# Latent attention's weight products and first keys formed in the cross-attention and router phases, with other load times and another order in the pair loop

**Profile.** One profiled execution on the slowest core, in us unless ns is written; L12 is line 12 of the kernel. 1 busy time (PEld: TensorE's weight loads), 2 busy tenths in 40 slices (PEclk: granted clock), 3 DMA queues, 4 the chain that ended last, 5 costly groups with the idle time before them and its releaser, 6 DMA issues. The chain is left out here.

```text
span 1466.2 us, 24927 instructions
## 1 busy us (share of the span) xinstructions
PE 1262.9 (86%) x9098; PEld 827.3 (56%) x9098; DVE 821.3 (56%) x1815; ACT 542.4 (37%) x1248; POOL 515.0 (35%) x596
## 2 busy tenths in 40 slices
PE   7999999441691787999999893999999999999998
PEld 4967868331351344677777682555555554444477
DVE  5364563546139575767776425466666675643343
ACT  4564635210022576666675321144444452000000
POOL 3453634412543368467567101222222212410000
PEclk9999999755696798999999776799999999999999
DMA  3010000880595202122221201110002003633100
GB/s 127 22 36 14 21 14 0 275 209 18 134 234 191 76 11 31 34 38 38 31 35 25 33 1 33 41 36 26 26 26 71 20 1 102 199 110 115 43 5 25
DMA packets 169047, 92.68 MB, mean 63 GB/s; under 512 B 91440, under 2 KB 161944, under 8 KB 168816
## 3 DMA queue, kind: packets, MB, share of 16 engines
q1 hardware_dynamic: 160784, 74.42, 19.7%
q0 software_dynamic: 4496, 13.33, 3.0%
q10 hardware_dynamic: 3664, 3.55, 0.7%
HBM read 76.82 MB, written 15.79 MB: 63 GB/s over the span
## 5 line engine op out<-in xcount | busy, mean ns | idle before, releaser
L2638 PE MATMUL la_banks<-la_xe,la_f_w 128*128 128x512 f32 x348 | 153.1, 598 | 3.6 <-DVE la_xe L3041 3.6
L1958 DVE SCALAR_TENSOR_TENSOR dh_front<-dh_pj,df_conv,dh_front 128x510 f32<-128x510 f32 x144 | 107.3, 745 | 75.8 <-ACT dh_front L1697 71.9
L3204 POOL TENSOR_TENSOR la_area<-la_area 128x512 f32<-128x512 f32 x48 | 60.0, 1273 | 198.7 <-DVE la_area L2896 196.6
L2638 PEld LDWEIGHTS la_banks<-la_xe,la_f_w 128*128 128x128 f32 x348 | 66.0, 192 | 84.8 <-issue 84.7
L2435 PE MATMUL la_banks<-xT,la_area 128*128 128x512 f32 x192 | 92.4, 616 | 0.6 <-ACT la_area L2755 0.6
L3041 DVE TENSOR_TENSOR la_xe<-xT,la_area 128x1024 f32<-128x1024 f32 x29 | 52.6, 1830 | 59.5 <-PE la_banks L2638 49.8
L337 POOL TENSOR_TENSOR wa_qkT<-wa_t_cos,wa_t_sin 128x512 f32<-128x512 f32 x40 | 50.8, 1270 | 98.7 <-DVE wa_t_sin L312 98.7
L2771 ACT ACTIVATE la_area<-la_banks,la_nmax 128x256 f32<-128x256 f32 x128 | 59.0, 477 | 58.4 <-DVE la_nmax L2905 57.8
L341 POOL TENSOR_TENSOR wa_masked<-wa_probs,const 128x384 f32<-128x384 f32 x64 | 63.6, 1000 | 30.0 <-ACT wa_probs L358 30.0
L2779 ACT COPY la_area<-la_banks 128x512 f32<-128x512 f32 x64 | 37.3, 588 | 86.8 <-PE la_banks L2477 86.8
L3224 POOL TENSOR_TENSOR la_o_rstd<-la_o_var,la_minus_half 128x1 f32<-128x1 f32 x8 | 6.4, 805 | 166.0 <-DVE la_o_var L3103 166.0
(11 more groups left out here) (567 smaller groups left out, 3003.3 us busy)
## 6 DMA issues: line engine op xcount, KB each, us to landing
placed<-mw_rows SPq DMA_DIRECT2D x8, 768.0 KB, 8.1
mw_gu<-in_L_ffn_w_gate SPq DMA_DIRECT2D x16, 384.0 KB
mw_gu<-in_L_ffn_w_up SPq DMA_DIRECT2D x16, 384.0 KB
mw_d<-in_L_ffn_w_down SPq DMA_DIRECT2D x16, 384.0 KB, 9.0
mw_rows<-placed SPq DMA_DIRECT2D x8, 768.0 KB, 5.3
la_area<-w_table POOLq DMA_DIRECT2D x6, 1024.0 KB, 12.6
la_f_w<-in_L_ffn_q_proj SPq DMA_DIRECT2D x32, 128.0 KB, 2.2
la_f_w<-in_L_ffn_k_proj SPq DMA_DIRECT2D x32, 128.0 KB, 2.4
```

The source lines that it names most:

```text
L1958: dve.scalar_tensor_tensor(dst, src[:, :, 0:SEQ - j], conv[:, a, m, D_CONV - 1 - j:D_CONV - j], dst, ALU.mult, ALU.add).then_inc(tapped, 1)
L2638: mm = pe.matmul(acc[c][m], f_w[n % SLOTS][:, m, k, :], xe[(n - U) % RING][:, k, :], start=first and k == 0, stop=last and k == KC - 1)
L3204: pool.tensor_tensor(qrot[:, c, n, :], prod[:, c, 2 * n, :], prod[:, c, 2 * n + 1, :], ALU.add).then_inc(rotated, 1)
```

**Timings so far.**

| what | value |
|---|---|
| time, median of 3 runs | 1469.24 us (1467.6 to 1472.36) |
| the profiled execution | 1467.93 us, span 1466.2 us |
| busy | PE 1262.9 us (86%), DVE 821.3 us, ACT 542.4 us, POOL 515.0 us |
| 300 to 360 us (end of cross attention, router) | PE 23.35 of 60 us, DVE 37.09 us, granted clock 0.56 |
| 900 to 940 us (start of latent attention) | PE 24.96 of 40 us, granted clock 0.62 |
| 1060 to 1100 us (latent pairs) | PE 39.70 of 40 us, DVE 27.80 us, ACT 17.14 us, POOL 8.38 us, granted clock 1.00 |

**Reference program.**

```python
x = layernorm(x + L0_attn(x))            # windowed attention
x = layernorm(x + L0_xattn(x, ctx_512))  # softmax of normed similarities
x = layernorm(x + L0_ffn(x))             # 64 experts, 6 of them a token, one shared expert
x = layernorm(x + L1_attn(x))            # gated delta rule
x = layernorm(x + L1_xattn(x, ctx_512))  # latent attention
x = layernorm(x + L1_ffn(x))             # mixture of attention experts

def L1_xattn(hidden_q, kv_c, Wq, w_kc_q, w_kc_kv, W_qr, W_kr, Wo):
    H, K, D_C, D_CQ, R = (16, 128, 64, 192, 64)
    q_hk = (hidden_q @ Wq.T).reshape(Bv, Sv, H, K)
    q_big = jnp.einsum('bshk,hkq->bshq', q_hk, w_kc_q)
    q_big = _apply_rope(q_big, sin_q, cos_q)
    kv_r = _apply_rope(kv_c, sin_k, cos_k)
    q_r = jnp.einsum('bshq,hqr->bhsr', q_big, W_qr)
    k_r = jnp.einsum('bld,hdr->bhlr', kv_r, W_kr)
    attn = jax.nn.softmax(jnp.einsum('bhsr,bhlr->bhsl', q_r, k_r), axis=-1)
    ctx_c = jnp.einsum('bhsl,bld->bhsd', attn, kv_r)
    ctx_lat = jnp.einsum('bhsd,hkd->bhsk', ctx_c, w_kc_kv)
    return ctx_lat.transpose(0, 2, 1, 3).reshape(Bv, Sv, H * K) @ Wo.T
```

**Patch.** The six weights of a pair are laid side by side on the host (`L1_xattn_pairs`), zero-padded. The context's rotation moves from VectorE at the start of latent attention to GpSimd in the cross attention; its transposes and the first pair's products are formed there too, and stored in DRAM as `latent`. The products of the other seven pairs are formed in the routed experts' phase, between the steps of the router, and stored as `pairs`. Latent attention loads finished products. The loads for cross attention and a part of the experts' (router, shared expert, cleared places, the first two of eight groups) are issued in the windowed attention; the gate and up weights of the other six groups come after the pairs' weights, which use their buffers. TensorE, ScalarE and VectorE go through the pair loop in a new order.

```diff
+                cross.prefetch(sp)
+                ew.prefetch(sp)
 ...
+    def prefetch(self, sp):
+        a = self.a
+        sp.dma_start(self.ctx_sb[:], a["ctxT"]).then_inc(self.kv_loaded, 16)
+        sp.dma_start(self.w_sb[:], a["L0_xattn_W_kT"]).then_inc(self.kv_loaded, 16)
+        sp.dma_start(self.b_sb[:], a["L0_xattn_b_k"].rearrange("(d o) -> d o", o=1)).then_inc(self.kv_loaded, 16)
+        for dst, name in ((self.g_sb, "L0_xattn_ln_gamma"), (self.be_sb, "L0_xattn_ln_beta")):
+            sp.dma_start(dst[:], a[name].rearrange("(o d) -> o d", o=1).to_broadcast([P, DIM])).then_inc(self.affine_loaded, 16)
+        sp.dma_start(self.lw[:], a["L1_xattn_pairs"][0]).then_inc(self.lw_loaded, 16)
 ...
-                sp.dma_start(ctx_sb[:], ctxT).then_inc(kv_loaded, 16)
-                sp.dma_start(w_sb[:], wkT).then_inc(kv_loaded, 16)
-                sp.dma_start(b_sb[:], bk.rearrange("(d o) -> d o", o=1)).then_inc(kv_loaded, 16)
-                sp.dma_start(g_sb[:], gamma.rearrange("(o d) -> o d", o=1).to_broadcast([P, DIM])).then_inc(affine_loaded, 16)
-                sp.dma_start(be_sb[:], beta.rearrange("(o d) -> o d", o=1).to_broadcast([P, DIM])).then_inc(affine_loaded, 16)
-                ew.prefetch(sp)
+                for g in range(M_EARLY, M_RING):
+                    ew.load_down(sp, g)
+                sp.wait_ge(ew.filled, 16 * TILES)
+                for n in range(X_H // 2 - 1):
+                    sp.dma_start(ew.pair_w[n], latent_w[n + 1]).then_inc(ew.pairs_loaded, 16)
+                sp.wait_ge(l_kept, 1)
+                sp.wait_ge(l_copied, 2)
+                sp.dma_start(latent, lo[:]).then_inc(l_stored, 16)
+                sp.wait_ge(l_stored, 16)
 ...
+                pe.wait_ge(l_rot, 2)
+                for t in range(TILES):
+                    mm = pe.transpose(kt[:, 1, CTX * t:CTX * t + CTX], kT[0:CTX, P * t:P * t + P], env.c("ident")[0:CTX, 0:CTX])
+                mm.then_inc(l_turned, 1)
+                pe.wait_ge(lw_loaded, 16)
+                pe.wait_ge(o_copied, 2)
+                for k in range(KC):
 ...
+                mm.then_inc(mo_done, 1)
+                pe.wait_ge(l_copied, 2)
 ...
+                act.wait_ge(l_turned, 1)
+                act.copy(kt2.rearrange("p (t d) -> p t d", d=CTX), kt[:, 1, :].rearrange("p (t d) -> p t d", d=CTX)).then_inc(l_kept, 1)
 ...
+                act.wait_ge(lo_cleared, 1)
+                act.wait_ge(absorbed, 1)
+                act.copy(wabs.rearrange("p (k n) -> p k n", k=KC), kp[:, :, 0:384])
 ...
-                ew.clear_source(pool)
 ...
+                pool.memset(mabs, 0.0).then_inc(lo_cleared, 1)
+                pool.wait_ge(kv_loaded, 48)
+                pool.wait_ge(lo_cleared, 1)
+                H3 = CTX // 2
+                per_batch = lambda x: x.rearrange("p (o t) -> p o t", o=1).to_broadcast([H3, BATCH, SEQ])
+                kr = ctx_sb[:].rearrange("p (b t) -> p b t", t=SEQ)
+                for n, low in enumerate((0, H3)):
+                    pool.tensor_tensor(kr_cos[low:low + H3, :, :], kr[low:low + H3, :, :], per_batch(env.c("k_cos")[low:low + H3, :]), ALU.mult).then_inc(l_prod, 1)
+                    pool.wait_ge(l_prod, 2 * n + 1)
+                    pool.tensor_tensor(kr_sin[H3 - low:2 * H3 - low, :, :], kr[low:low + H3, :, :], per_batch(env.c("k_sin")[low:low + H3, :]), ALU.mult).then_inc(l_prod, 1)
+                    pool.wait_ge(l_prod, 2 * n + 2)
+                for h in range(2):
+                    pool.tensor_tensor(kT[CTX * h:CTX * h + CTX, :].rearrange("p (b t) -> p b t", t=SEQ), kr_cos[:], kr_sin[:], ALU.add).then_inc(l_rot, 1)
+                    pool.wait_ge(l_rot, h + 1)
 ...
-        for g in range(M_RING):
+        for g in range(M_EARLY):
             self.load_gate_up(sp, g)
             self.load_down(sp, g)
 ...
+        OTHERS = X_H // 2 - 1
+        FREED = ((2,), (3,), (4, 5), (6, 7))
         keysT = hp[0:M_E, :, :].rearrange("p a b -> p (a b)")
         with nc.Block() as block:
             @block.sync
             def _(sp):
+                for n in range(OTHERS):
+                    sp.wait_ge(pw_kept, n + 1)
+                    sp.dma_start(pairs[n + 1], pw[n % 2]).then_inc(pw_stored[n % 2], 16)
+                    if n >= 3:
+                        for g in FREED[n - 3]:
+                            ew.load_gate_up(sp, g)
 ...
+                def absorb(n):
+                    w_q, w_kcq, w_qr, w_kr, w_kv, w_o = pair_weights(ew.pair_w[n])
+                    if n == 0:
+                        pe.wait_ge(ew.pairs_loaded, 16 * OTHERS)
+                        pe.wait_ge(s_silu, 2)
+                    else:
+                        pe.wait_ge(wabs_kept, n)
+                    for k in range(KC):
+                        bank = tp[:, k, 0:384].rearrange("p (n c) -> p n c", n=3)
+                        kcq0, kcq1 = (w_kcq[:, h, :].rearrange("p (n c) -> p n c", n=2) for h in range(2))
+                        w0, w1 = w_q[:, 0, P * k:P * k + P], w_q[:, 1, P * k:P * k + P]
+                        pe.matmul(bank[:, 0:2, 0:X_HALF], w0, kcq0, start=True, stop=True)
+                        pe.matmul(bank[:, 0:2, X_HALF:P], w1, kcq1[:, :, 0:32], start=True, stop=True)
+                        mm = pe.matmul(tp[:, k, 256:384].rearrange("p (n c) -> p n c", n=2), w1, kcq1[:, :, 32:X_HALF], start=True, stop=True)
+                    mm.then_inc(wabs_done, 1)
+                    if n == 0:
+                        pe.wait_ge(s_copied, 2)
+                    else:
+                        pe.wait_ge(pw_kept, n)
+                    for m in range(3):
+                        pe.matmul(ht[:, 0, P * m:P * m + P], w_qr[:, P * m:P * m + P], w_kr.rearrange("p h c -> p (h c)"), start=True, stop=True)
+                    for h in range(2):
+                        mm = pe.matmul(ht[CTX * h:CTX * h + CTX, 1, 0:DIM], w_kv[:, h, :], w_o[:, h, :], start=True, stop=True)
+                    mm.then_inc(mabs_done, 1)
+                absorb(0)
                 pe.wait_ge(keyed, 1)
                 for t in range(TILES):
                     mm = pe.transpose(hp[0:M_E, t // 4, P * (t % 4):P * (t % 4) + P], key[:, t, :], env.c("ident"))
                 mm.then_inc(keys_turned, 1)
+                for n in range(1, OTHERS - 2):
+                    absorb(n)
                 pe.wait_ge(listed, 2)
                 pe.transpose(op[:, 1, 0:M_E], heads[:].rearrange("e j s -> e (j s)"), env.c("ident")[0:M_E, 0:M_E])
                 pe.transpose(op[:, 1, M_E:2 * M_E], tails[:].rearrange("e j s -> e (j s)"), env.c("ident")[0:M_E, 0:M_E]).then_inc(lists_turned, 1)
+                for n in range(OTHERS - 2, OTHERS):
+                    absorb(n)
 ...
-                        pe.wait_ge(s_silu, 2)
+                        pe.wait_ge(wabs_kept, OTHERS)
 ...
+                act.wait_ge(pw_cleared, 1)
+                for n in range(OTHERS):
+                    m3, heads2 = pw[n % 2][:, 768:1152].rearrange("p (n c) -> p n c", n=3), ht[:, 0, 0:256].rearrange("p (n c) -> p n c", n=2)
+                    act.wait_ge(wabs_done, n + 1)
+                    if n >= 2:
+                        act.wait_ge(pw_stored[n % 2], 16 * (n // 2))
+                    act.copy(pw[n % 2][:, 0:768].rearrange("p (k n) -> p k n", k=KC), tp[:, :, 0:384]).then_inc(wabs_kept, 1)
+                    act.wait_ge(mabs_done, n + 1)
+                    act.copy(m3[0:X_HALF, 0:2, 0:CTX], heads2[0:X_HALF, :, 0:CTX])
+                    act.copy(m3[X_HALF:P, 0:2, CTX:P], heads2[X_HALF:P, :, CTX:P])
+                    act.copy(m3[:, 2, CTX:P], ht[:, 0, 256 + CTX:384])
+                    act.copy(pw[n % 2][:, 1152:1408], ht[:, 1, 0:DIM]).then_inc(pw_kept, 1)
 ...
+                for n in range(2):
+                    dve.wait_ge(pw_stored[n], 16 * ((OTHERS + 1 - n) // 2))
 ...
+                pool.wait_ge(mabs_done, 3)
 ...
-                sp.dma_start(kraw, ctxT).then_inc(loaded, 16)
-                for i in range(PAIRS):
-                    h = i * NH
-                    if i >= 1:
-                        sp.wait_ge(absorbed, i)
-                        sp.wait_ge(mo_done, i)
 ...
+                for n, dst in (("wabs", wm[0]), ("kvT", kvT), ("kvt", kvt.rearrange("p t d -> p (t d)")), ("mo", mo[:, 0, :])):
+                    sp.dma_start(dst, latent[:, L_AT[n]:L_AT[n] + dst.shape[1]]).then_inc(loaded, 16)
+                for i in range(1, PAIRS):
+                    if i >= 2:
+                        sp.wait_ge(qc_done, 2 * i - 2)
+                    sp.dma_start(wm[i % 2], pairs[i, :, 0:1152]).then_inc(wm_loaded[i % 2], 16)
+                    if i >= 3:
+                        sp.wait_ge(po_done, BATCH * (i - 2))
+                    sp.dma_start(mo[:, i % 3, :], pairs[i, :, 1152:PW_SIZE]).then_inc(mo_loaded[i % 3], 16)
 ...
-                def absorb(i):
 ...
-                def output_weights(i):
 ...
-                    if c == 0:
```

(141 more changed lines are left out.)

228 lines of the change are left out of this document (92 added, 136 removed).

**Estimate beforehand.** It took TensorE to bound the latent pairs and a serial chain the start of that phase. The terms 14 + 22 + 2 - 8 = 30 us saved gave 1439 us, between 1423 and 1456 us.

**Effect.** New time over old: 0.9765, so faster.

The changed kernel takes 1434.65 us, the median of four runs (1431.36 to 1442.17), beside 1468.45 us of the kernel before: a ratio of 0.9765 (95% interval 0.9734 to 0.9796), 33.8 us saved. The forecast was 1439 us.

A forecast was written before the change was run, and what follows sets the result against it.

The forecast's parts named there:

- The pairs: Second term, latent attention's pair loop: weight products of pairs 1 to 7 leave TensorE, 22 us saved, some holes allowed for.
- The start: First term, latent attention from first issue to first query matmul: 19.8 us before, only four loads afterwards, 14 us saved.
- the time of the four loads: At the start of latent attention, loads of finished data were estimated to take 5.5 us.
- The cross attention: Third term: early loads shorten the 8.6 us router wait, the weights' store and GpSimd's rotation cost some; 2 us saved.
- The experts: Fourth term, a cost: late gate and up weights, 5 MB of stores and products delaying the router's transposes, 8 us lost.
- The opposite case that the forecast named: Late expert weights and router products cost 35 us, pairs save 10, start 14: about 1478 us; slower was given 0.07.
- The four terms: Savings of 14 us at the start, 22 in the pairs, 2 in cross attention, and 8 us lost around the experts.

**Why the forecast time held, and where its steps missed.**

**The main cause.** 24.4 of the 33.8 us come from the pair loop of latent attention, 312.6 us before and 288.2 us after, and 11.5 us from the start of that phase, 19.8 us and 8.2 us. In the loop TensorE sets the pace (busy 303.1 of 312.6 us before, 281.7 of 288.2 after), and the products of weights alone, which the change forms in earlier phases, were 21.4 us of its work.

**The pairs: size right, reason half wrong.** The forecast took 22 us for the products that leave TensorE, and feared that the new order would leave holes in it. The size was a judgement: the five groups of the products sum to 30.6 us of overlapping busy times in the kernel before, and TensorE's busy time fell by 21.4 us in fact. As for the holes, it is the old order that leaves them. With the products taken out but the old order kept, TensorE was busy 281.4 us and the loop took 300.9 us, so only 11.7 us were saved. Seven times, once a pair, TensorE then waited 0.87 us for VectorE to free the output bank and 0.67 us for ScalarE's copy of the transposed softmax weights, 10.8 us together, in the places where weight products had stood and covered these steps. With the new order and matmuls of the products' shapes put back, it took 309.7 us, 2.9 us less than before. Neither part makes the gain by itself: 11.7 and about 2.9 us alone, 24.4 us together.

**The start: 14 us forecast, 11.5 measured.** The mis-sized term is the time of the four loads: the forecast put it at 5.5 us, with no row behind it but the 3.9 us that the context's load had needed; it was 8.2 us. The four loads bring 1,472 KB, and the first query waits for all of them. With that query waiting for the first load alone (576 KB) it came after 6.3 us. Yet with all four awaited it came after 6.45 us in the variant without weight products in the experts' phase, and after 7.7 to 8.5 us in the others. So 5.5 us was too little in every run, and what part of the excess the three later loads have stays open.

**The cross attention: 2 us forecast, 3.9 measured, by opposite effects.** Earlier loads cut the wait at the phase's end from 8.6 to 2.6 us, as the forecast said; a wait of 5.2 us for loads ahead of TensorE's first matmul of the phase, which the forecast did not name, is gone too. GpSimd's rotation of the context delays the norms, as it said too: three of VectorE's eight scalings took about 2 us in the place of 0.4, and the eight took 8.2 us, not 2.8. With the rotation left out the phase took 45.0 us, not 52.4, but in that run the router's stretch was 8.2 us longer. There TensorE was still at the weight products for 4.6 us after the lists were ready, the products ahead of them having taken 19.1 us at a mean granted clock of 0.63, and not 13.5 us at 0.93, and the rows that the experts gather were waited for 7.8 us; a variant with the rotation in place waited 7.55 us for them as well. So that longer stretch is not shown to come from the shorter phase.

**The experts: 8 us lost by the forecast, 5.7 in the profile.** Router and experts took 169.2 us before and 174.9 us after, but 169.5, 171.7 and 174.2 us in three variants that were edited elsewhere only, and 169.5 us with all of the products, their stores and the late weights taken out of it (1430.7 us in the whole, 3.9 less). The term was too large. The DMA share between 360 and 420 us did rise, from 0.66 to 0.88, but none of TensorE's waits in the expert phase is put down to a load of weights. Nor did the products hold up the router's transposes in the changed kernel, as the forecast had feared: TensorE waited for VectorE ahead of both sets of them, 4.7 and 1.0 us. How much of the 5.7 us is the change's and how much the run's is not settled. The opposite case that the forecast named, 35 us lost here and only 10 saved in the pairs (its terms make 1480 us, not the 1478 given), came in neither part.

**Where luck helped.** The four terms missed by 2.5 us too much (start), 2.4 too little (pairs), 1.9 too little (cross attention) and a cost 2.3 too large (experts). That is 9.1 us of misses, but the first cancels against the others, so the sum of 30 us is only 3.8 us from the 33.8 measured. In part that is luck.

**What the profile alone would have hidden.** In the profiled execution the delta rule, which the change does not touch, took 429.4 us, beside 421.5 before; in the five variants it took 421.3 to 427.8 us with the same code. Its engines other than TensorE were busy as long as before (VectorE 257.0 us both times), while TensorE's matmuls took 8.5 us more at a mean granted clock of 0.89, not 0.90. The shortest of them (421.3 us, without the rotation) has the highest clock, 0.91. But the longest, 427.8 us without weight products in the experts' phase, has TensorE busy 379.5 us, only 1.8 more than before, at 0.90; so the clock is not all of it. Five of the six profiles with the changed code lie 3 to 8 us above the one profile of before, so that the change has a part in it cannot be excluded.

**What to carry to other kernels.**

When work is taken from the engine that sets the pace, look at what it covered: in a fixed order of steps it may be the filler between a step and the answer that the next step needs, and here the rest had to be put into a new order to get the whole time back (11.7 us without, 24.4 with). Work that is moved into idle time of another phase costs what it blocks there, as the rotation did with VectorE's scalings (5.4 us) and as products ahead of an urgent step did in one run (4.6 us). Before a longer stretch is put down to a change, compare the granted clock and the same stretch in runs with the same code. Compare phase by phase, the untouched ones too: here one of them differed by 7.9 us and hid a quarter of the gain in the profile.

**What the runs showed of the hardware that was not expected.**

VectorE's scaling of a float32 tile in SBUF by per-partition scalars took 0.4 us by itself and up to 2.2 us while GpSimd ran multiplications of 1.99 us; TensorE, which waits for each scaled tile, started 0.13 us after a GpSimd operation had begun (268.14 behind 268.01 us, 270.21 behind 270.08), which fits one scaling getting in between two of GpSimd's operations. With the GpSimd operations gone all eight took 0.40 to 0.44 us. The Trainium skill, "SBUF — State Buffer" (Terms), says that VectorE and GpSimd arbitrate for one pair of ports, held exclusively for a whole instruction, so that the loser is blocked and does not share; the trace agrees, with 2.2 us beside 0.4. By the Trainium skill's "VectorE: DVE Perf Modes" (Mode 2×_2P), a float32 operation with one tensor input from SBUF is of the kind that takes both read ports; the scaling is one, and no run here shows the mode itself. The softmax's normalisation in the pairs, the same kind of operation, also became longer in the new order (busy 43.0 us before and 50.3 us after, for 128; 43.0 us with the old order put back). That cost little there, since VectorE does not set the pace: TensorE waited for it 0.9 us in all. Why it became longer was not tested.
